# Swapping two VectorE steps in the tile loop of a mixture-of-experts kernel: the hidden residual before the input residual

## The chip, the cores and the metric

One NeuronCore of a Trainium2 chip. The metric is device time in microseconds of one execution. A "row" below is a line of a view of the profiled execution.

## The reference

Input `x` is (8, 512, 256) in fp32. Each token is layer-normalised over its 256 features, normalised over the 512 time steps of its sequence, and modulated by a gamma and beta made from a subject embedding. Then comes a mixture of eight experts with the two best chosen per token:

```python
probs = softmax(h_flat @ router_w)
gates, idx = top_k(probs, 2);  gates = gates / gates.sum(-1)
combine = zeros((N, E)).at[arange(N)[:, None], idx].add(gates)
hid  = relu(einsum('nd,edf->nef', h_flat, exp_w1) + exp_b1)   # 256 -> 1024, 8 experts
eout = einsum('nef,efd->ned', hid, exp_w2) + exp_b2           # 1024 -> 256
y    = einsum('ned,ne->nd', eout, combine)
return x + y
```

N is 4096 tokens, so there are 8192 pairs of token and expert.

## The kernel before, in words

The kernel has a first phase (to about 120 us) that makes the modulated rows, the router's choice, and the table that sorts the pairs by expert. It also splits every expert weight into an fp16 high part (`whi`) and an fp16 rest (`wlo`), both kept on chip. The second phase, which the change touches, goes over 71 tiles of 128 pairs; all pairs of a tile belong to one expert. Everything is ordered by semaphores written by hand; each engine runs its instructions in the order of its own program. The loops are unrolled, except for some of the first phase.

For tile t the work goes like this:

- GpSimd gathers the 128 rows (`gather`, L384) and, at the end, scatters the result with an add (`scatter`, L393).
- TensorE transposes the gathered rows into PSUM bank 4 (`tile_transpose`, L657).
- ScalarE writes the high fp16 part of the transposed tile (`tile_hi`, L531) and signals `s_hi`. VectorE then writes the rest, bank minus high part (`tile_lo`, L1004), and signals `s_lo`. The two are the right-hand operands of the first product.
- TensorE makes the hidden layer in two halves of 512 features (`products`, L691). Each 128-feature block takes six matmuls: high by high, high by rest, rest by high, for two halves of the 256 inputs.
- ScalarE applies bias and relu to a half (`relu`, L524, four instructions) and signals `s_relu`. VectorE copies it to fp16 (`split_hi`, L1010) and then writes the rest (`split_lo`, L1015), which signals `s_split`. These are the left-hand operands of the second product.
- TensorE makes the second product (L698), three matmuls per block of 128 features, with one half of `products` behind the first product.
- VectorE adds the expert's bias (`bias_y`, L1020), ScalarE multiplies by the gate (`gate_y`, L538).

Beside that VectorE finds out which token stands in each slot of tile t + 3 (`tokens_compare`, `tokens_count`, `tokens_place`, `tokens_index`, L974 to L996) from a small product of TensorE (`slot_table`, L647), and prepares the operand of the one for tile t + 4 (`slot_steps`, L968).

TensorE's step t is `products(0, ...)`: first half of tile t with the second product of the second half of tile t - 2. Then `tile_transpose(t + 1)`, `slot_table(t + 3)`, and `products(1, ...)`: second half of tile t with the second product of the first half of tile t - 1. In front of a `products` call stand its waits, all before its first weight load:

```python
if t is not None and half == 0:
    pe.wait_ge(s_lo, t + 1)                    # L666, tile_lo(t)
if ty is not None:
    pe.wait_ge(s_split, 2 * ty + yhalf + 1)    # L668, split_lo of one or two tiles before
if t is not None and t > 0:
    pe.wait_ge(s_relu, 2 * t + half - 1)       # L671, the hidden bank is free
```

The weights' place on chip depends on the tile's expert, a number that is only known at run time. So the addresses are formed in registers, by register instructions that L682 and L684 (`pe.lower_ap`) put between these waits and the first weight load of each block. The expert numbers come into registers by a load from SBUF, on TensorE for eight tiles at a time, on VectorE and ScalarE for four (`experts`, L205 to L209).

VectorE's step t is, in order: `gate(t)`, `bias_y(t - 2)`, which waits for TensorE's step t to end its `products(0, ...)`, `slot_steps(t + 4)`, `split_hi` of the first half, `tokens_compare(t + 3)`, `tile_lo(t + 1)`, `split_lo` of the first half, `tokens_count`, `split_hi` of the second half, which waits for the relu of that half, `tokens_place`, `split_lo` of the second half, `tokens_index`. `split_lo` waits for its own `split_hi` through the counter `s_dv`.

Of the kernel before, what the change touches and what calls it, by code (L numbers as in the profile page):

```python
# [51 lines left out]
def moe_kernel(nc, x, ids, ln_g, ln_b, subj_emb, hyp_w1, hyp_b1, hyp_w2, hyp_b2, sty_w1, sty_b1,  # L52
# [13 lines left out]
    with ExitStack() as ctx:  # L66
# [672 lines left out]
        def _(ve):  # L739
# [117 lines left out]
            with ve.Fori(1, B // 2) as g:  # L857
                for par in range(2):
                    b = g * 2 + par
                    at = g * (2 * L) + (par - 2) * L + 8  # L860
# [9 lines left out]
            at = (B - 2) * L + 8  # L870
# [93 lines left out]
            def slot_steps(t, par):  # L964


                for h in range(NH):
                    ins = V.tensor_scalar(step16[:, par, h, :], slotrow, stcol[:, h:h + 1], cst[:, bass.ds(t + C_NEGT, 1)],  # L968
                                          ALU.subtract, ALU.is_ge)
                ins.then_inc(s_step, 1)  # L970
# [3 lines left out]
            def tokens_compare(t, par):  # L974
                ve.wait_ge(s_tab, t + 1)
                V.tensor_scalar(junk, bk_tab[:, 0:P], cst[:, bass.ds(t + C_SLOTCOL, 1)], None, ALU.is_le).then_inc(s_dv, 1)
                V.tensor_tensor_reduce(rj[:, :], bk_tab[:, P:P + 2], cst[:, C_TOK2:C_TOK2 + 2], 1.0, 0.0,
                                       ALU.mult, ALU.add, rt[:, par, 1:2]).then_inc(s_dv, 1)

            def tokens_count(par, done):  # L980
                ve.wait_ge(s_dv, done)
                V.tensor_reduce(rt[:, par, 0:1], junk, AX_X, ALU.add).then_inc(s_dv, 1)

            def tokens_place(par, done):
                ve.wait_ge(s_dv, done)
                V.tensor_scalar(rt[:, par, 2:3], rt[:, par, 0:1], float(P), qcol, ALU.is_ge, ALU.mult)
                V.scalar_tensor_tensor(out=rt[:, par, 3:4], in0=rt[:, par, 0:1], scalar=float(JB), in1=rt[:, par, 1:2],
                                       op0=ALU.mult, op1=ALU.add).then_inc(s_dv, 1)

            def tokens_index(t, par, done):  # L990

                if isinstance(t, int) and t == 2:
                    ve.wait_ge(s_gh[par], 16)
                ve.wait_ge(s_dv, done)
                V.tensor_tensor(idxg[par][:, :], rt[:, par, 2:3], rt[:, par, 3:4], ALU.add)
                V.tensor_tensor(tok[:, bass.ds(t, 1)], rt[:, par, 2:3], rt[:, par, 3:4], ALU.add).then_inc(s_tok, 1)  # L996

            def gate(t, par, e):

                V.tensor_copy(gates[:, bass.ds(t, 1)], hg[:, par, bass.ds(e + D, 1)]).then_inc(s_gate, 1)  # L1000

            def tile_lo(t, par):
                ve.wait_ge(s_hi, t + 1)
                V.tensor_tensor(hTlo[:, par, :], bk_g[:, 0:D], hThi[:, par, :], ALU.subtract).then_inc(s_lo, 1)  # L1004

            def split_hi(t, par, half):

                ve.wait_ge(s_relu, 2 * t + half + 1)
                a, b = half * 512, half * 512 + 512
                V.tensor_copy(hidhi[:, par, a:b], hid32[:, par, a:b]).then_inc(s_dv, 1)  # L1010

            def split_lo(par, half, done):
                a, b = half * 512, half * 512 + 512
                ve.wait_ge(s_dv, done)
                V.tensor_tensor(hidlo[:, par, a:b], hid32[:, par, a:b], hidhi[:, par, a:b], ALU.subtract).then_inc(s_split, 1)  # L1015

            def bias_y(t, par, e):

                ve.wait_ge(s_ym, 2 * t + 2)
                V.scalar_tensor_tensor(out=ysum[:, par, :], in0=bk_y[par][:, 0:D], scalar=1.0 / WSCALE,  # L1020
                                       in1=b2row[:, bass.ds(e * D, D)], op0=ALU.mult, op1=ALU.add).then_inc(s_ys, 1)
# [11 lines left out]
            at = links_batches  # L1033
# [17 lines left out]
            def step(t, par, at, e, e_y):  # L1051
                def tile(u):
                    return not isinstance(u, int) or 0 <= u < TILES

                other, tokens = 1 - par, tile(t + 3)
                gate(t, par, e)
                if tile(t - 2):
                    bias_y(t - 2, par, e_y)
                if tile(t + 4):
                    slot_steps(t + 4, par)  # L1060
                split_hi(t, par, 0)
                if tokens:
                    tokens_compare(t + 3, other)
                if tile(t + 1):
                    tile_lo(t + 1, other)
                split_lo(par, 0, at + 1)
                n = 1
                if tokens:
                    tokens_count(other, at + 3)
                    n = 4  # L1070
                split_hi(t, par, 1)
                if tokens:
                    tokens_place(other, at + 4)
                split_lo(par, 1, at + n + 1)
                if tokens:
                    tokens_index(t + 3, other, at + 6)
                return 6 if tokens else 2

            for t in range(TILES):
                if t % 4 == 0:  # L1080
                    es = experts(ve, t)
                at += step(t, t % 2, at, es[2 + t % 4], es[t % 4])
# [50 lines left out]
```

## Time and profile before

| | us |
|---|---|
| median of 3 runs | 544.19 (543.89 to 544.44) |
| the profiled execution | 544.19 |
| its span (first to last instruction) | 542.5 |
| TensorE busy | 465.7 (86% of the span) |
| VectorE busy | 399.0 (74%) |
| ScalarE busy | 290.7 (54%) |
| GpSimd busy | 280.5 (52%) |

In the rows PE is TensorE's matmuls, PEld its weight loads, PEldq the sequencer that feeds them, DVE is VectorE, ACT is ScalarE, POOL is GpSimd. All starts are us from the start of the span. A row of the timeline can hold several neighbouring instructions of one line (x4), and a VectorE row can begin a little before the one ahead of it ends, since its instructions overlap at their edges. In square brackets stands how long the engine was idle before, and what released it; "issue" means that no semaphore of another engine explains it.

### The profile page before, as it was taken

The page shows a single profiled execution, that of the slowest core. Times are in us where ns is not written, and L with a number is a line of the kernel's source. Part 1 is how long each engine was busy: PE and PEld are TensorE (multiplying, and loading weights), DVE is VectorE, ACT ScalarE, POOL GpSimd, SP SyncE. Part 2 cuts the span into 40 slices and gives each one's busy share as a digit, 9 for nine tenths or more (in the row PEclk, how much of TensorE's full clock was granted, in tenths as well). Part 3 has the DMA queues.
Part 4 walks back from the last instruction along what each step waited for, and adds up shares of the span by engine and source line. Part 5 has one row for each costly group of instructions (what it writes and reads, how often), then busy time and mean ns, then how long its engine had stood idle before and what let it go on. Part 6 is the DMA issues. An engine that isn't in the chain of part 4 may idle for free.

```text
span 542.5 us, 16211 instructions
## 1 busy us (share of the span) xinstructions
PE 465.7 (86%) x5671; PEld 437.9 (81%) x5671; DVE 399.0 (74%) x1488; ACT 290.7 (54%) x819; POOL 280.5 (52%) x426
## 2 busy tenths in 40 slices
PE   1357666707999999999999999999999999999990
PEld 1356656606999999999999999999999999999990
DVE  3688998897677787777777777777777777877650
ACT  2879877703555455554555545555555554555540
POOL 5032223545465566565665556565556556665542
PEclk9999999999999999999999999999999999999997
DMA  8989996241232322323223232232322323223221
GB/s 270 342 310 323 343 357 213 45 130 29 36 50 50 52 48 48 49 52 51 47 47 51 52 51 47 47 51 51 51 46 48 51 49 53 45 49 51 50 32 19
DMA packets 36417, 51.36 MB, mean 95 GB/s; under 512 B 7804, under 2 KB 29718, under 8 KB 36214
## 3 DMA queue, kind: packets, MB, share of 16 engines
q0 software_dynamic: 16128, 27.59, 25.9%
q1 hardware_dynamic: 20214, 22.78, 12.9%
q8 instruction: 47, 0.77, 0.6%
q14 instruction: 28, 0.23, 0.1%
HBM read 32.24 MB, written 18.11 MB: 93 GB/s over the span
## 4 chain that ended last, share of the span: by engine, by line
PE 76%; DVE 9%; issue 5%; DMA 4%; ACT 2%; POOL 2%; DVEq 0%; POOLq 0%; ACTq 0%
PE bank L691 34%; PE bank L698 33%; PE bank L657 3%; DMA out_rows<-xs 2%; PE bank L647 1%; PE bank L586 1%; DMA xs<-h_rows,idxg 1%; PE bank L567 1%; ACT whi L474 1%; DVE wlo L852 1%; POOL out_rows L401 1%; DMA xs<-in_x 1%; POOL hT L319 1%; DVE xn L950 1%; PE bank L577 1%
## 5 line engine op out<-in xcount | busy, mean ns | idle before, releaser
L698 PE MATMUL bank<-whi,stage 128*128 x1136 | 276.9, 273 | 0.0
L524 ACT ACTIVATE hT<-bank,vcol 128x128 f32<-128x128 f32 x568 | 162.4, 368 | 194.1 <-PE bank L691 194.0
L691 PE MATMUL bank<-xn,whi 128*128 128x128 f16 x2272 | 220.3, 220 | 2.2 <-DVE xn L1004 1.1
L691 PEld LDWEIGHTS bank<-xn,whi 128*128 x2272 | 171.6, 98 | 15.7 <-issue 4.8
L691 PE MATMUL bank<-xn,wlo 128*128 128x128 f16 x1136 | 156.7, 220 | 0.0
L698 PE MATMUL bank<-wlo,stage 128*128 x568 | 154.8, 273 | 0.0
L401 POOL DMA_INDIRECT out_rows<-xs,idxs x71 | 119.4, 1681 | 24.3 <-issue 24.3
L1010 DVE CAST stage<-hT 128x512 f16<-128x512 f32 x142 | 62.0, 437 | 75.6 <-ACT hT L524 61.0
L698 PEld LDWEIGHTS bank<-whi,stage 128*128 128x128 f16 x1136 | 111.1, 98 | 6.6
L298 POOL TENSOR_TENSOR held_gp<-zero 1x1 f32<-1x1 f32 x150 | 36.2, 241 | 133.5 <-DVE tok L996 100.7
L1015 DVE TENSOR_TENSOR stage<-hT,stage 128x512 f16<-128x512 f32 x142 | 96.9, 682 | 0.1
L390 POOL DMA_INDIRECT xs<-h_rows,idxg x71 | 71.0, 1000 | 35.0 <-issue 33.3
L691 PEld LDWEIGHTS bank<-xn,wlo 128*128 x1136 | 87.7, 98 | 0.0
L698 PEld LDWEIGHTS bank<-wlo,stage 128*128 128x128 f16 x568 | 55.6, 98 | 0.1
L1020 DVE SCALAR_TENSOR_TENSOR xn<-bank,hrow 128x256 f32<-128x256 f32 x71 | 30.2, 425 | 20.9 <-PE bank L698 20.9
L968 DVE TENSOR_SCALAR xn<-cst,stcol 128x128 f16<-128x128 f32 x142 | 42.3, 340 | 0.0
L577 PE MATMUL bank<-cst,hT 128*128 128x128 f32 x64 | 15.7, 426 | 29.5 <-POOL hT L319 28.2
L538 ACT ACTIVATE xs<-xn,gates 128x256 f32<-128x256 f32 x71 | 37.8, 532 | 3.1 <-DVE xn L1020 3.1
L577 PEld LDWEIGHTS bank<-cst,hT 128*128 128x128 f32 x64 | 12.7, 226 | 32.3 <-POOL hT L319 22.0
L531 ACT ACTIVATE xn<-bank 128x256 f16<-128x256 f32 x71 | 28.4, 400 | 14.8 <-PE bank L657 14.8
L852 DVE SCALAR_TENSOR_TENSOR wlo<-stage,whi 128x2048 f32 (+1 forms) x14 | 32.0, 2290 | 1.1 <-ACT whi L474 0.4
L657 PE MATMUL bank<-cst,xs 128*128 128x128 f32 x142 | 27.7, 277 | 3.8 <-DMA xs<-h_rows,idxg 3.8
(145 smaller groups left out, 500.3 us busy)
## 6 DMA issues: line engine op xcount, KB each, us to landing
stage<-in_L_cond_exp_w SPq DMA_DIRECT2D x16, 1024.0 KB, 8.6
xs<-in_x POOLq DMA_DIRECT2D x8, 512.0 KB, 6.6
out_rows<-xs POOLq DMA_DIRECT2D x8, 512.0 KB, 7.8
h_rows<-hrow SPq DMA_DIRECT2D x8, 512.0 KB, 10.6
xs<-h_rows,idxg POOLq DMA_INDIRECT x71
out_rows<-xs,idxs POOLq DMA_INDIRECT x71
hrow<-in_L_cond_exp_b SPq DMA_DIRECT2D x1, 1024.0 KB, 4.7
cst<-in_consts SPq DMA_DIRECT2D x1, 243.5 KB
```

What stands on the lines that cost most here:

```text
L298: gp.tensor_tensor(held_gp[:, kind:kind + 1], zero[0:1, 0:1], zero[0:1, 0:1], ALU.add).then_inc(s_held[kind], 1)
L390: gp.indirect_dma_start(out=hg[:, par, :], out_offset=None, in_=h_dram, in_offset=bass.IndirectOffsetOnAxis(ap=idxg[par][:, 0:1], axis=0)) ...
L401: gp.indirect_dma_start(out=out, out_offset=bass.IndirectOffsetOnAxis(ap=idxs[par][:, 0:1], axis=0), in_=yout[:, par, :], in_offset=None, ...
L524: ins = nc.scalar.activation(hid32[:, par, c * P:(c + 1) * P], bk_hid[half][:, (c - 4 * half) * P:(c - 4 * half + 1) * P], ACT.Relu, bias= ...
L538: nc.scalar.activation(yout[:, par, :], ysum[:, par, :], ACT.Copy, scale=gates[:, bass.ds(t, 1)]).then_inc(s_yo, 1)
L657: ins = nc.tensor.transpose(bk_g[:, k * P:(k + 1) * P], hg[:, par, k * P:(k + 1) * P], ident)
L691: hid_ins = nc.tensor.matmul(o, lhs[w, k], h[:, par, k * P:(k + 1) * P], start=(n == 0), stop=(n == 3 * KD - 1))
L698: y_ins = nc.tensor.matmul(bk_y[par_y][:, 0:D], h[:, par_y, c * P:(c + 1) * P], rhs[w], start=(n == 0), stop=(n == 3 * FC - 1))
L852: V.scalar_tensor_tensor(out=wlo[:, bass.ds(at, UNIT)], in0=stage[:, slot, :], scalar=WSCALE, in1=whi[:, bass.ds(at, UNIT)], op0=ALU.mult, ...
L968: ins = V.tensor_scalar(step16[:, par, h, :], slotrow, stcol[:, h:h + 1], cst[:, bass.ds(t + C_NEGT, 1)], ALU.subtract, ALU.is_ge)
L1010: V.tensor_copy(hidhi[:, par, a:b], hid32[:, par, a:b]).then_inc(s_dv, 1)
L1015: V.tensor_tensor(hidlo[:, par, a:b], hid32[:, par, a:b], hidhi[:, par, a:b], ALU.subtract).then_inc(s_split, 1)
```

## The change

In VectorE's step the residual of the hidden first half (`split_lo`, 128 x 512, L1015) is issued ahead of the residual of the next tile's input (`tile_lo`, 128 x 256, L1004), and no longer behind it. No instruction is added, removed or resized, and no wait is changed.

```diff
                 split_hi(t, par, 0)
                 if tokens:
                     tokens_compare(t + 3, other)
+                split_lo(par, 0, at + 1)
                 if tile(t + 1):
                     tile_lo(t + 1, other)
-                split_lo(par, 0, at + 1)
                 n = 1
                 if tokens:
                     tokens_count(other, at + 3)
```

## Rows read from the trace of the kernel before

**Rows 1.** The page: busy time, share of the span and instructions of each engine.
```profile
PE 465.7 (86%) x5671; PEld 437.9 (81%) x5671; DVE 399.0 (74%) x1488; ACT 290.7 (54%) x819; POOL 280.5 (52%) x426
```
**Rows 2.** The page: shares of the chain that ended last, by engine.
```profile
PE 76%; DVE 9%; issue 5%; DMA 4%; ACT 2%; POOL 2%; DVEq 0%; POOLq 0%; ACTq 0%
```
**Rows 3.** Busy time by window: the tile loop (us, busy of each engine, clock, DMA).
```profile
183.52:500.25 316.73, 316.66 (x4258) 299.65 (x4256) 235.96 (x952) 165.61 (x560) 189.54 (x280) 1.00 0.30 49
```
**Rows 4.** Timeline of VectorE over one tile (start us, us, engine line operation).
```profile
314.03 0.42 DVE L1020 SCALAR_TENSOR_TENSOR xn<-bank,hrow 128x256 f32<-128x256 f32 x1 [0.39 <-PE bank L698]
...
314.89 0.41 DVE L1010 CAST stage<-hT 128x512 f16<-128x512 f32 x1
...
315.57 0.41 DVE L1004 TENSOR_TENSOR xn<-bank,xn 128x256 f16<-128x256 f32 x1
315.90 0.67 DVE L1015 TENSOR_TENSOR stage<-hT,stage 128x512 f16<-128x512 f32 x1
316.50 0.27 DVE L982 TENSOR_REDUCE rt<-xn 128x1 f32<-128x128 f32 x1
```
**Rows 5.** Timeline of the weight loads over the same tile.
```profile
313.62 0.25 PEld L657 LDWEIGHTS bank<-cst,xs 128*128 128x128 f32 x2
...
316.60 0.32 PEld L691 LDWEIGHTS bank<-xn,whi 128*128 x4
...
319.25 0.25 PEld L657 LDWEIGHTS bank<-cst,xs 128*128 128x128 f32 x2
```
**Rows 6.** Timeline: weight loads of a tile with an idle stretch, VectorE behind it.
```profile
302.18 0.25 PEld L657 LDWEIGHTS bank<-cst,xs 128*128 128x128 f32 x2
...
305.43 0.23 PEld L691 LDWEIGHTS bank<-xn,whi 128*128 x4 [0.28 <-issue]
...
307.99 0.25 PEld L657 LDWEIGHTS bank<-cst,xs 128*128 128x128 f32 x2
...
308.52 0.42 DVE L1020 SCALAR_TENSOR_TENSOR xn<-bank,hrow 128x256 f32<-128x256 f32 x1
```
**Rows 7.** Lines L682 and L684, window 315.99 to 316.20: duration ns, first and last start.
```profile
L682 PEldq FUSED_REGOPS  x1: 74/74/74, 316.0 to 316.0; - x1
L684 PEldq ALU_OP  x1: 32/32/32, 316.1 to 316.1; - x1
```
**Rows 8.** Loop's start: timeline, L671 and L682 in windows at 130.5 and 130.7.
```profile
130.20 0.42 DVE L1004 TENSOR_TENSOR xn<-bank,xn 128x256 f16<-128x256 f32 x1
L671 PEldq EVENT_SEMAPHORE  x1: 1909/1909/1909, 128.7 to 128.7; - x1
L682 PEldq FUSED_REGOPS  x1: 69/69/69, 130.7 to 130.7; - x1
130.83 0.11 PEld L691 LDWEIGHTS bank<-xn,whi 128*128 x2 [1.11 <-issue]
```
**Rows 9.** Timeline of the first phase: a weight load at a fixed address behind VectorE.
```profile
16.13 0.22 DVE L824 TENSOR_SCALAR sT<-bank,vcol 64x8 f32<-64x8 f32 x1 [0.47 <-PE bank L602]
16.40 0.28 PEld L605 LDWEIGHTS bank<-sT,hrow 64*128 64x128 f32 x1 [0.41 <-DVE sT L824]
```
**Rows 10.** Line L207, whole run: loads of expert numbers (duration ns min/median/max).
```profile
L207 DVEq TENSOR_LOAD <-etile x18: 805/1139/1166, 127.7 to 510.8; - x18
L207 PEldq TENSOR_LOAD <-etile x9: 1071/1083/1260, 122.8 to 485.0; - x9
```
**Rows 11.** Timeline of a tile behind VectorE's load of expert numbers.
```profile
285.28 0.25 PEld L657 LDWEIGHTS bank<-cst,xs 128*128 128x128 f32 x2
...
285.98 0.42 DVE L1020 SCALAR_TENSOR_TENSOR xn<-bank,hrow 128x256 f32<-128x256 f32 x1
...
287.51 0.41 DVE L1004 TENSOR_TENSOR xn<-bank,xn 128x256 f16<-128x256 f32 x1
```

## The prediction

> **What bounds the kernel now.** I read the page's busy shares first, then the chain, then a window over the tile loop, and last the timeline of single tiles. TensorE is busy 86% of the span and VectorE 74% [rows 1]; TensorE makes 76% of the chain that ended last, VectorE 9% [rows 2]. In the tile loop TensorE is busy 316.66 of 316.73 us, with the full clock granted [rows 3]. So there the period of a tile is TensorE's own: 319.25 - 313.62 = 5.63 us [rows 5]. A change on VectorE can win nothing there; it costs something as soon as one of its results comes later than TensorE asks for it. Two results matter, the two that change places.
>
> I count from the start *a* of the tile's transpose loads (L657, 313.62). TensorE's second half of the tile before ends, and the next first half begins, at 316.60 = *a* + 2.98 (the weight load; it is taken in early, behind a matmul still running) [rows 5]. Where the load itself came late, the next *a* followed 307.99 - 305.43 = 2.56 us behind it [rows 6]. A load that starts up to *a* + 5.63 - 2.56 = *a* + 3.07 therefore costs nothing, and each us behind that point is a us of the period.
>
> **The step that is moved back: tile_lo.** It runs from 315.57 to 315.98 (0.41 us) and ends at *a* + 2.36 [rows 4]. With split_lo ahead of it, it starts later by what split_lo takes of the engine, from its start to that of the next instruction: 316.50 - 315.90 = 0.60 us [rows 4]. Nothing ahead of the pair moves, and split_lo does not stall in its new place: its split_hi ended at 315.30 and it would start at 315.57 [rows 4]. So tile_lo ends at *a* + 2.96. It seems to be in time by 0.11 us; what decides is how long TensorE takes from there to its weight load.
>
> That is not the bare signal. Behind the wait stand the register instructions that form the weight addresses. The trace shows them: TensorE's sequencer starts the one of L682 (74 ns) just after 316.0, when tile_lo has ended at 315.98, and the one of L684 (32 ns) at 316.1 [rows 7, 4]. So the sequencer already stands at this wait today, ahead of its engine, and the addresses are made while earlier matmuls still run. Release to start about 0.04, 74 ns, a step of about 0.04, 32 ns, and about 0.06 from the last register instruction to the load: 0.25 us. The only place where the load itself waited for tile_lo bears it out: tile_lo ended at 130.20 + 0.42 = 130.62, the sequencer's wait of 1909 ns ended with it, one register instruction of 69 ns followed, and the load started at 130.83: 0.21 us, with one register instruction where the loop has two [rows 8]. Bounds: a load at a fixed address came 16.40 - 16.35 = 0.05 us behind VectorE's end [rows 9]; above, 0.21 plus the second instruction and a gap as long again as the first, 0.30 to 0.35. I take 0.25, nearest to rows 7 and 8.
>
> The stall of a plain tile: 2.96 + 0.25 - 3.07 = **0.14 us**.
>
> **Tiles next to a load of expert numbers.** VectorE loads them every four tiles, 18 times, TensorE every eight, 9 times [rows 10].
> - Behind VectorE's load, bias_y starts at 285.98 = *a* + 0.70 where a plain tile has 314.03 = *a* + 0.41 [rows 11, 4]. That delay hangs on the end of TensorE's second half, and so shrinks by the 0.14 that *a* itself has moved: 0.15 is left, and the stall is 0.14 + 0.15 = 0.29 us. Eight such tiles.
> - Where TensorE has its own load, its weight load is already late, 305.43 = *a* + 3.25 [rows 6]. tile_lo's end at *a* + 2.96 falls inside that, so nothing is added. Eight tiles. In the tile behind each, bias_y starts at 308.52 = *a* + 0.53 [rows 6], 0.12 later than in a plain tile; *a* has not moved further than today, so the stall is 0.14 + 0.12 = 0.26.
>
> **Sum** over the 66 steady tiles from 138 to 511 us: 42 x 0.14 = 5.9; 8 x 0.29 = 2.3; 8 x 0.26 = 2.1; 8 x 0. Together 10.3 us. The first tiles wait for gathers and the last ones have slack; nothing for them.
>
> **The step that is moved forward: split_lo.** It ends 0.34 us sooner (the 315.57 to 315.90 of tile_lo). Its reader is `products(1, ...)` of the next TensorE step, over 5 us later, so the gain is hidden whole. The four instructions behind the pair (tokens_count and on) keep their place, since the pair takes as long as before. Queued behind TensorE's wait are the whole of its loop and through it relu, bias_y and the gathers; they slide with *a* and have no fixed appointment. ScalarE and GpSimd are half idle [rows 1]. The clock was at its upper level, 2.4 GHz, throughout the loop [rows 3], and also around the idle 0.28 us before a late load; gaps of 0.14 should not lower it. If they did, every matmul would pay; I give that to the rival that is worse.
>
> The profiled execution took 544.19 us, the median of the runs; its span is 542.5, with 1.7 us around it that the change leaves alone. Forecast: 544.2 + 10.3 = **554.5 us** (+1.9%). By release times of 0.20 and 0.30: 42 x 0.09 + 2.3 + 8 x 0.21 = 7.8 and 42 x 0.19 + 2.3 + 8 x 0.31 = 12.8, so 552.0 to 557.0 (the 2.3 stays, as the stall ahead of it takes back what the release adds).
>
> **Rivals.**
> - *The release costs the bare signal, 0.05 us.* Then a plain tile loads at *a* + 3.01, ahead of 3.07, and pays nothing; the eight late ones pay 0.70 + (2.96 - 0.41) + 0.05 - 3.07 = 0.23, those behind TensorE's own load 0.06: 2.3 us, so 546.5. For it: the fixed-address load [rows 9]. Against it: the register instructions run behind tile_lo's end today [rows 7], and 0.21 was seen [rows 8]. The Trainium skill, "Perfetto Trace Analysis", Tensor Engine Instruction, says that a matmul or weight load is pushed into a wait queue and waits there while the sequencer goes on to decode; by that rule addresses would be ready at the release, and the sum would be this rival's 546.5. The rows disagree for this wait. 13 in 100.
> - *The sequencer, once held back, does not get ahead again,* and the register instructions between the first blocks (0.07 to 0.12 us each, at least one more per tile) come to stand open too, or the clock falls: 59 tiles x 0.12 = 7 us more, 561. Against it: behind the late load of rows 6 the half took its 2.56 us. 8 in 100.
> - *No change.* tile_lo's delay is hidden because the load may come later than *a* + 3.07, or the order on VectorE costs less than 0.60: 544.2. It decides if delay and release together stay under 0.71. Against it: 0.60 + 0.21. 6 in 100.
> - *Faster.* The idle stretches before the load at *a* + 3.25 would be waits for split_lo and not for the expert numbers, and go when it signals 0.34 sooner. Price: 8 or 9 x 0.18 (3.25 - 3.07) = 1.5 us, so 542.7. It would need TensorE to reach the wait for `s_split` before split_lo ends; it asks for a result of a tile or more before, and the stretches come every eighth tile, like TensorE's load of 1083 ns [rows 10]. 5 in 100.
>
> **Numbers.** The forecast has 68 in 100. The range reaches down to the bare signal's case, 546, and up to 558 (a release of 0.32); outside are the worse rival and the two without a loss, 19 in 100. The forecast's own range is 552.0 to 557.0. Three runs lie within 0.3 us of each other, so I call under 0.2% (1.1 us) no change: slower 0.68 + 0.13 + 0.08 = 0.89, same 0.06, faster 0.05.
>
> **What the changed profile would show.** tile_lo (L1004) starting at *a* + 2.55 and ending at *a* + 2.96; split_lo of the first half ahead of it with unchanged 0.67 us; before the first L691 load of each tile an idle of about 0.14 us; that load about 0.25 us behind tile_lo's end; a period of 5.77 in plain tiles, 5.92 in the eight late ones, 5.89 behind TensorE's loads of expert numbers, 5.81 at these loads, as now; all else in the loop unchanged relative to *a*. Wrong would be: a load at 0.05 behind tile_lo, a period of 5.63, open gaps at other blocks, a lower clock, or tile_lo starting earlier than *a* + 2.5.

## The result and the profile after

The changed kernel takes 557.84 us (median of 4 runs, 557.31 to 559.39) against 544.04 us before: ratio 1.026, 95% interval 1.0241 to 1.0279, so 13.8 us slower. Forecast were 10.3 us and 554.5 us, from a sum that holds one cost; the runs below show two. The profiled execution took 561.23 us.

Busy time by window over the tile loop, from the third transpose load to the last, of the changed kernel (stretch, length, then busy time of TensorE, weight loads, VectorE, ScalarE, GpSimd, and the clock granted):

```profile
136.20:534.29 398.09, 392.85 (x5169) 359.67 (x5167) 287.84 (x1143) 201.08 (x679) 238.45 (x337) 1.00 0.29 47
```

And the same stretch of the kernel before:

```profile
132.68:517.04 384.36, 384.27 (x5166) 363.75 (x5166) 284.66 (x1144) 200.43 (x679) 227.56 (x337) 1.00 0.30 49
```

The loop is 398.09 - 384.36 = 13.7 us longer. Before, TensorE was idle in it for 0.1 us, now for 5.2. (TensorE's busy time grew too, from 384.27 to 392.85 us for the same matmuls, so most of the lost time stands in the records of matmuls and not between them: the lengthening is read from the length of the stretch, not from the busy time.) The granted clock stays at 1.00, the upper level. The further 3.5 us of this one execution stand ahead of the loop, which begins at 136.20 and not at 132.68; the run "again" below shows that they are not the change's.

The wait that was forecast is there. VectorE in the tile from 299.9 on, changed kernel, timeline:

```profile
300.43 0.42 DVE L1020 SCALAR_TENSOR_TENSOR xn<-bank,hrow 128x256 f32<-128x256 f32 x1 [0.68 <-PE bank L698]
...
301.28 0.52 DVE L1010 CAST stage<-hT 128x512 f16<-128x512 f32 x1
...
302.04 0.68 DVE L1015 TENSOR_TENSOR stage<-hT,stage 128x512 f16<-128x512 f32 x1
302.65 0.41 DVE L1004 TENSOR_TENSOR xn<-bank,xn 128x256 f16<-128x256 f32 x1
```

And the weight loads around it:

```profile
300.01 0.25 PEld L657 LDWEIGHTS bank<-cst,xs 128*128 128x128 f32 x2
...
303.29 0.24 PEld L691 LDWEIGHTS bank<-xn,whi 128*128 x4 [0.31 <-issue]
...
305.86 0.25 PEld L657 LDWEIGHTS bank<-cst,xs 128*128 128x128 f32 x2
```

split_lo (L1015) now runs ahead of tile_lo (L1004), which starts 0.61 us behind it and ends at 303.06. The weight load follows at 303.29, 0.23 later, and the next transpose 305.86 - 303.29 = 2.57 us behind that; [rows 6] had 2.56. In front of the load, [rows 5] had no idle time, and here it is 0.31.

What was not forecast is in the first half of the same tile: split_hi (L1010) takes 0.52 us, where [rows 4] had 0.41, and everything behind it is late by that much. One tile on it is worse, and GpSimd shows why. VectorE, changed kernel:

```profile
307.13 0.67 DVE L1010 CAST stage<-hT 128x512 f16<-128x512 f32 x1
```

GpSimd in both tiles, and the weight load of the second:

```profile
300.56 0.99 POOL L390 DMA_INDIRECT xs<-h_rows,idxg  x1 [0.49 <-issue]
...
306.56 0.99 POOL L390 DMA_INDIRECT xs<-h_rows,idxg  x1 [0.49 <-issue]
...
309.29 0.24 PEld L691 LDWEIGHTS bank<-xn,whi 128*128 x4 [0.46 <-issue]
```

The gather's instruction (L390) ends at 307.55, 0.42 behind the start of split_hi, and split_hi takes 0.67. In the tile before, the gather ended at 301.55, 0.27 behind it, and split_hi took 0.52. In both, split_hi ends 0.25 us behind the gather's end. That is how a cast of 0.42 looks that is held up until another instruction has ended. I counted this over the first-half casts of the 69 tiles that have a gather near them. In the kernel before, the gather's end falls 0.15 to 0.46 us behind split_hi's start ("the stretch" below) in 2 tiles, and both casts are long (0.5 us or more). In the changed one it falls there in 30 tiles, and 26 are long; the other four take 0.43 to 0.49. Outside the stretch no first-half cast of either kernel is longer than 0.43. (Some casts of second halves, which have no gather near them, take up to 0.61 us as well, but in both kernels: 9 of 0.5 us or more before, 5 after. They are not what changed.)

Why now? The gather is released by the end of VectorE's step, by `s_tok` and `s_gate`, and that step ends with the half of TensorE that lies *before* its new wait. split_hi of the next first half hangs on *a*, which lies *behind* the wait. With a wait of 0.13 us between the two, the gather slides 0.13 us towards the front of split_hi: from a start 0.43 ahead of it (314.46 against the 314.89 of [rows 4]) to one 0.56 or 0.57 ahead of it (306.56 against 307.13). GpSimd in the kernel before:

```profile
314.46 0.99 POOL L390 DMA_INDIRECT xs<-h_rows,idxg  x1 [0.50 <-issue]
```

The gather of the tile at 300.01 lies behind a longer wait (the period ahead of it was 5.92 us, 0.29 above 5.63) and started 301.28 - 300.56 = 0.72 ahead, which is 0.43 + 0.29.

### The profile page after: what moved, and what is told of

It reads as the page before. It is cut to its first block, busy times and chain, and to the rows that moved or that the text cites. A ratio compares the mean times of both kernels' runs of the same rounds, so it can differ in the third digit from the quotient of the medians.

```text
span 559.5 us, 16211 instructions
## 1 busy us (share of the span) xinstructions
PE 473.8 (85%) x5671; PEld 433.5 (77%) x5671; DVE 402.1 (72%) x1488; ACT 291.3 (52%) x819; POOL 293.4 (52%) x426
## 4 chain that ended last, share of the span: by engine, by line
PE 75%; DMA 8%; issue 6%; DVE 5%; POOL 3%; ACT 2%; POOLq 0%; DVEq 0%; ACTq 0%
PE bank L691 35%; PE bank L698 32%; DMA out_rows<-xs 6%; PE bank L657 3%; PE bank L586 2%; POOL hT L319 2%; PE bank L647 1%; PE bank L577 1%; POOL out_rows L401 1%; DVE xn L950 1%; DMA xs<-in_x 1%; PE bank L567 1%; DMA out_rows<-xs,idxs 1%; DVE wlo L852 1%; DMA xs<-h_rows,idxg 1%
## 5 line engine op out<-in xcount | busy, mean ns | idle before, releaser
L691 PEld LDWEIGHTS bank<-xn,whi 128*128 x2272 | 167.2, 98 | 34.3 <-issue 24.5
L401 POOL DMA_INDIRECT out_rows<-xs,idxs x71 | 115.5, 1627 | 20.1 <-issue 20.1
L1010 DVE CAST stage<-hT 128x512 f16<-128x512 f32 x142 | 65.6, 462 | 74.0 <-ACT hT L524 56.5
L298 POOL TENSOR_TENSOR held_gp<-zero 1x1 f32<-1x1 f32 x150 | 41.4, 276 | 138.4 <-DVE tok L996 104.4
L1015 DVE TENSOR_TENSOR stage<-hT,stage 128x512 f16<-128x512 f32 x142 | 97.0, 683 | 0.2
L390 POOL DMA_INDIRECT xs<-h_rows,idxg x71 | 72.6, 1023 | 35.0 <-issue 33.3
L586 PEld LDWEIGHTS bank<-rw,hT 128*128 128x128 f32 x128 | 28.1, 333 | 4.1 <-POOL hT L319 4.1
```

The costliest lines, as they stand in the source:

```text
L298: gp.tensor_tensor(held_gp[:, kind:kind + 1], zero[0:1, 0:1], zero[0:1, 0:1], ALU.add).then_inc(s_held[kind], 1)
L390: gp.indirect_dma_start(out=hg[:, par, :], out_offset=None, in_=h_dram, in_offset=bass.IndirectOffsetOnAxis(ap=idxg[par][:, 0:1], axis=0)) ...
L401: gp.indirect_dma_start(out=out, out_offset=bass.IndirectOffsetOnAxis(ap=idxs[par][:, 0:1], axis=0), in_=yout[:, par, :], in_offset=None, ...
L586: ins = nc.tensor.matmul(bk_log[par][:, j * E:(j + 1) * E], hT[:, par, k * T + j * P:k * T + (j + 1) * P], rw[:, k * E:(k + 1) * E], start ...
L691: hid_ins = nc.tensor.matmul(o, lhs[w, k], h[:, par, k * P:(k + 1) * P], start=(n == 0), stop=(n == 3 * KD - 1))
```

## The experiments

**again.** The changed kernel, unaltered.

> The changed kernel unaltered, for a second profile. Theory P (port): 17 us more in the profiled execution than before it are 13.7 in the tile loop and 3.5 ahead of it; the 3.5 are not the change's, so a second profile has another first phase (loop's first transpose load between 132 and 137 us) and again about 13 to 14 us more in the loop; split_hi of the first half is again 0.5 to 0.69 us in 25 to 40 tiles, and just in those in which the gather on GpSimd ends 0.17 to 0.45 us behind split_hi's start. Rival S (the first phase belongs to the change): it starts at 136 again, and the loop is the same. Time by both 557 to 559.

Measured: 558.04 us (557.56 to 558.39). The profiled execution took 558.39. Its loop, first transpose load to last as above:

```profile
132.77:531.00 398.23, 393.01 (x5170) 359.63 (x5167) 287.90 (x1143) 201.08 (x679) 235.55 (x337) 1.00 0.29 47
```

The loop begins at 132.77, as in the kernel before, and is 13.9 us longer. So the 3.5 us ahead of it are not the change's, and a loop that is 13.7 to 13.9 us longer is the whole of the 13.8 us between the medians. 30 gathers end in the stretch and 26 casts are long again.

**addr_first.** TensorE's three waits at the head of a half, put behind the register instructions that form its first addresses.

```diff
-                if t is not None and half == 0:
-                    pe.wait_ge(s_lo, t + 1)
-                if ty is not None:
-                    pe.wait_ge(s_split, 2 * ty + yhalf + 1)
-                if t is not None and t > 0:
...
-                    pe.wait_ge(s_relu, 2 * t + half - 1)
...
+                    if i == 0:
+                        if t is not None and half == 0:
+                            pe.wait_ge(s_lo, t + 1)
+                        if ty is not None:
+                            pe.wait_ge(s_split, 2 * ty + yhalf + 1)
+                        if t is not None and t > 0:
+                            pe.wait_ge(s_relu, 2 * t + half - 1)
```

> The changed kernel, with TensorE's weight addresses of the first block formed ahead of its waits and no longer behind them. Theory A (0.17 of the 0.23 us from tile_lo's end to the weight load are register instructions): the load starts 0.05 to 0.1 us behind tile_lo, plain tiles take 5.63 to 5.65, only tiles behind VectorE's loads of expert numbers pay, and with a few long split_hi the time is 546 to 549. Rival B (the 0.23 are the signal's way and TensorE's start whatever stands behind the wait): 557 to 558, unchanged.

Measured: 547.35 us, ratio to before 1.0081 (1.0052 to 1.0109); loop 387.89 us, 3.5 longer than before and no longer 13.7. A plain tile, VectorE:

```profile
232.21 0.68 DVE L1015 TENSOR_TENSOR stage<-hT,stage 128x512 f16<-128x512 f32 x1
232.81 0.41 DVE L1004 TENSOR_TENSOR xn<-bank,xn 128x256 f16<-128x256 f32 x1
```

And the weight loads of the same tile:

```profile
230.27 0.25 PEld L657 LDWEIGHTS bank<-cst,xs 128*128 128x128 f32 x2
...
233.28 0.29 PEld L691 LDWEIGHTS bank<-xn,whi 128*128 x4
...
235.90 0.25 PEld L657 LDWEIGHTS bank<-cst,xs 128*128 128x128 f32 x2
```

tile_lo ends at 233.22 and the load starts 0.06 behind it, at *a* + 3.01. The period is 5.63. The order on VectorE is the changed one; only what stands behind TensorE's wait is different. So 0.17 of the 0.23 us are register instructions. In most tiles nothing slides any more, and most of the collisions are gone too: 8 gathers end in the stretch, and their 8 casts are long. Rival B is out.

**gather_late, gather_late5 and its control.** Idle GpSimd operations in front of each gather, two or five, with counters of their own; the five also in the kernel before.

```diff
-                carry(t, 0)
+                [carry(t, k) for k in (3, 4, 5, 6, 7, 0)]
```

> The changed kernel, with two idle GpSimd operations more in front of each gather. Theory P: split_hi is held up while the gather's end falls into it; the gather ends 0.4 us or more later relative to split_hi, behind it, so every split_hi of a first half takes 0.42 again, plain tiles take 5.76, and the time falls to 554 to 555, which is the sum of the prediction. Rival R (the long split_hi comes from the later order on VectorE or from TensorE's reads, not from the gather): 557 to 559 as before, long split_hi in some 30 tiles.

> The changed kernel, with five idle GpSimd operations in front of each gather. Two of them moved the gather by only 0.07 us, since 0.2 of the sequencer's 0.49 us behind them fell away; five should move it by about 0.4, so that in a plain tile it starts 0.16 us ahead of split_hi and ends 0.84 behind its start. Theory P (the gather's end inside split_hi holds split_hi up): hardly a long split_hi, the loop 9 to 10 us longer than before instead of 13.7, 553 to 554.5 us. Rival R (the long ones have another cause): 15 to 30 long, 556 to 558.

> The control: the same five operations in the kernel before the change. If 0.4 us of delay are free for the gathers, 543.9 to 544.5 us and no wait of the transposes for rows; if not, slower, and the run above has to be read with this loss taken off.

Measured with two: 557.55 us, outside the 554 to 555 of my theory and inside the rival's time; but 17 gathers that end in the stretch, and 16 long casts, not the "some 30" of the rival. The timeline shows that the two operations had moved the gather by only 0.07 us, as part of the 0.49 us between the last operation and the gather ran beside them. So this was no test of the theory. With five, the edit did what it should. GpSimd in a plain tile of gather_late5:

```profile
302.46 0.91 POOL L298 TENSOR_TENSOR held_gp<-zero 1x1 f32<-1x1 f32 x6 [1.04 <-DVE tok L996]
303.52 1.00 POOL L390 DMA_INDIRECT xs<-h_rows,idxg  x1 [0.15 <-issue]
```

VectorE beside it:

```profile
303.70 0.41 DVE L1010 CAST stage<-hT 128x512 f16<-128x512 f32 x1
```

The gather starts 0.18 ahead of split_hi and ends 0.82 behind its start; split_hi takes 0.41. No gather ends in the stretch in any tile and no first-half cast is longer than 0.48 (10 of them take 0.48, each with a gather that begins 0.02 to 0.03 behind its start). The loop:

```profile
134.76:527.93 393.17, 392.29 (x5166) 359.76 (x5167) 283.88 (x1141) 199.78 (x676) 289.62 (x671) 1.00 0.29 48
```

It is 8.8 us longer than before and 4.9 shorter than in the changed kernel. Its time is 555.44 us (554.68 to 559.13), 1 us above what I expected and 11.8 above the 543.64 of the kernel before, measured beside it. Its loop begins 2.1 us later than before (134.76 against 132.68). The control shows a loss of its own: 547.9 us against 543.64, with a loop that begins 2.1 us later too and is 2.85 us longer, since in three tiles the rows came late (an idle time of about 1 us at L657 before each); gather_late5's own profile has none of these behind its start. I rest the 8.8 us on the loop of that one profile, not on its time.

**gather_waits and its control.** Each gather waits for the split_hi that it would collide with, in the changed kernel and in the one before.

```diff
                     gp.wait_ge(s_gate, t - 1)
+                    gp.wait_ge(s_dv, 76 + 6 * (t - 2) + 1)
                 carry(t, 0)
```

> The changed kernel, with each gather waiting for the split_hi of the first half of VectorE's step two tiles ahead, so that no gather can end inside it. Theory P (two costs: the wait at TensorE and a split_hi held up by a gather that ends in it): no long split_hi at all, plain tiles 5.76, tiles behind VectorE's loads 5.9, the loop 9.3 us longer than before instead of 13.7, 553.3 to 554.5 us. Rival R (long split_hi has another cause and the gather's end only goes with it): some 15 to 30 stay long, 556 to 558. Rival Q (the rows come too late for their transpose): TensorE waits for the gather's DMA at L657, over 558.

> The control: the same wait in front of each gather, in the kernel before the change. All theories but Q: no change, 543.9 to 544.5, as TensorE has no stall there. Rival Q: slower, by what the rows are late; then the run above can't be read.

Measured: 562.09 us and, for the control, 560.88 us. Rival Q held: the gather is now too late for its rows, and the times can't be used. The profile says one thing: no gather ends in the stretch, and only one first-half cast, at 364.35 and with no gather near, takes over 0.43 us (0.52). The loop, 399.02 us, can't be split into shares. Six waits of the transposes for rows take 1.03 + 0.84 + 1.29 + 1.22 + 0.87 + 0.80 = 6.05 of it, and 393.0 would be left, close to gather_late5. But the tile behind each such wait took 5.58 to 5.59 us where its neighbours took 5.79, so the waits cost less than they last; and the control's loop is 398.69 us, 14.3 longer than before, with waits for rows of some 16 us. So this is no second measurement of the 8.8.

**index_early.** tokens_index ahead of split_lo of the second half, in the changed kernel.

```diff
-                split_lo(par, 1, at + n + 1)
                 if tokens:
                     tokens_index(t + 3, other, at + 6)
+                split_lo(par, 1, at + n + 1)
```

> The changed kernel, with tokens_index ahead of split_lo of the second half, so that the gather is released about 0.6 us sooner. Theory P: the gather ends before split_hi of the first half starts (about -0.1 us against +0.43), split_hi is 0.42 everywhere, 554 to 555.5 us: the same end as by the later gather, from the other side. Rival R: 557 to 559. Rival Q (gathers only need to be late, because something waits for the rows): slower or same as the changed kernel.

Measured: 556.26 us (555.49 to 557.31), 1 to 2 us under the changed kernel. But not for the reason I gave. The gather did not move forward by 0.6: it also waits for `gate` (`s_gate`), which still runs behind split_lo. VectorE in a plain tile:

```profile
190.14 0.68 DVE L1015 TENSOR_TENSOR stage<-hT,stage 128x512 f16<-128x512 f32 x1
190.75 0.15 DVE L1000 COPY gates<-xs 128x1 f32 x1
...
192.14 0.41 DVE L1010 CAST stage<-hT 128x512 f16<-128x512 f32 x1
```

GpSimd beside it:

```profile
191.70 0.99 POOL L390 DMA_INDIRECT xs<-h_rows,idxg  x1 [0.48 <-issue]
```

The gather starts 0.44 ahead of split_hi: 0.12 *later* than in the changed kernel. Gate is its last releaser in both kernels, and gate itself now starts later: 1.40 us behind the start of the second half's split_hi, where the changed kernel has 1.27. The gather ends behind the cast in most tiles. 15 gathers end in the stretch, 14 casts are long. In all runs with 15 or more such gathers most of their casts are long: 26 of 30, 26 of 30, 16 of 17, 14 of 15.

**count_first.** The kernel before, with tokens_count and not split_lo ahead of tile_lo.

```diff
+                n = 1
+                if tokens:
+                    tokens_count(other, at + 3)
+                    n = 4
                 if tile(t + 1):
                     tile_lo(t + 1, other)
                 split_lo(par, 0, at + 1)
```

> The kernel before, with tokens_count (and no split_lo) put ahead of tile_lo. tile_lo then ends 0.2 to 0.3 us later, at 2.6 to 2.7 behind the transpose's load, and its weight load could start at 2.85 to 2.9, ahead of the 3.07 from which it costs. Threshold theory: no change, 543.9 to 544.6. Rival (every delay of tile_lo is paid, 66 tiles by 0.2 to 0.3): 555 to 560.

Measured: 544.81 us, ratio 1.0019 (0.9995 to 1.0043), 0.2 above my bound; loop 385.01 us, 0.65 longer. tile_lo ends 2.67 us behind the transpose load (at 299.74, with 297.07), and the period is 5.64. VectorE there:

```profile
299.13 0.29 DVE L982 TENSOR_REDUCE rt<-xn 128x1 f32<-128x128 f32 x1
299.33 0.41 DVE L1004 TENSOR_TENSOR xn<-bank,xn 128x256 f16<-128x256 f32 x1
```

A delay of 0.3 us in every tile cost 0.65 us in all, where each delay paid would have cost about 20. Two thirds of the 0.65 lie in two tiles, those at 234.68 and 461.21, which took 5.86 and 5.85 us: they have the long first-half casts (0.69 and 0.54) that the kernel before has too, without cost there. The threshold is real: a delay is free up to 3.07 - 2.36 - 0.23 = 0.48 us, and split_lo takes 0.60.

**load_four, twice.** TensorE's expert numbers for four tiles at a time, in the kernel before.

```diff
-                if t % 8 == 0:
-                    es = experts(pe, t, 8)
-                step(t, t % 2, es[t % 8:][:3])
+                if t % 4 == 0:
+                    es = experts(pe, t, 4)
+                step(t, t % 2, es[t % 4:][:3])
```

> The kernel before, with TensorE's expert numbers loaded for four tiles at a time instead of eight (18 loads of 6 values instead of 9 of 10). Theory: the load of 10 values takes 1.08 us, more than the sequencer's lead, and leaves 0.19 us idle 8 times; the load of 6 values took 0.75 us on ScalarE and fits into the lead, so 542.3 to 542.9. Rival: the load's time is the same for 6 values on TensorE (VectorE's takes 1.14): 17 gaps of 0.19, 545.8.

> TensorE's expert numbers loaded four tiles at a time in the kernel before, once more, to narrow the interval of the time: 1.2 to 1.6 us faster than before by the loop of its first profile (382.92 against 384.36 us); rival: the first phase's scatter hides it, no difference.

Measured: 542.36 us, ratio 0.9982 (0.9958 to 1.0005), and again 542.11 us, ratio 0.9972 (0.9957 to 0.9986). The loops are 382.92 and 382.91 us, 1.44 shorter than before; no tile takes 5.8 us any more. Line L207, whole run of load_four:

```profile
L207 PEldq TENSOR_LOAD <-etile x18: 814/820/1007, 121.7 to 505.2; - x18
```

A load of 6 values takes 0.82 us where one of 10 took 1.08 [rows 10], and that fits into the sequencer's lead. This is the version that beats both kernels: by 1.44 us against the one before in the loop of either profile, and by 1.5 in the second pair of medians (542.11 against 543.64); the interval of the first pair reaches to no difference.

## Why the prediction was right and wrong

- *The period is TensorE's own, and a load up to a + 3.07 is free:* held. 0.3 us of delay were free (count_first), and loads late by more were followed by 2.57 us.
- *tile_lo is 0.60 us later and ends at a + 2.96:* held where split_hi is not held up. gather_late5 has 304.97 + 0.41 = 305.38 with *a* at 302.43, which is 2.95. Where split_hi is held up, tile_lo is late by that as well.
- *The release takes 0.25 us, with the register instructions behind the wait:* the mechanism was right, the size 0.02 too high. It is 0.23 in nearly every tile, and 0.06 with the addresses formed ahead (addr_first). The rival of the bare signal gave 546.5 for that case and addr_first measured 547.35. The Trainium skill, "Perfetto Trace Analysis", Tensor Engine Instruction, puts the semaphore wait of a matmul or weight load into a queue behind the sequencer. The trace of addr_first agrees: there the weight load itself carries the wait, and starts 0.06 us behind tile_lo. In the changed kernel the wait is carried by the register instruction of L682 and not by the load: there the sequencer itself waited, and the load came at 0.23. A plain tile takes 5.76, where 5.77 was forecast.
- *Tiles behind VectorE's load pay 0.29, those behind TensorE's 0.26:* too much for most. Where no cast is held up long (gather_late5), the eight tiles behind VectorE's loads take 5.76 to 5.80 us, a stall of 0.13 to 0.17, and seven of the eight behind TensorE's take 5.76 to 5.77, a stall of 0.13. The 0.29 rested on a load of 1.14 us; in gather_late5 VectorE's loads mostly took 1.01. In the changed kernel three tiles behind a load of 1.14 to 1.15 us did take 5.92 to 5.94, as forecast. The eight tiles at TensorE's loads took 5.81 to 5.82 in six cases, as before. In all the loop of gather_late5 is 8.8 us longer, where the sum had 10.3; some 0.6 of the 8.8 are the ten casts of 0.48, so the waits alone are about 8.2.
- *All else in the loop slides with a; gathers have no fixed appointment:* this is the step that failed. I had seen that VectorE's load of expert numbers hangs on TensorE's second half and not on *a*, and took the shift of 0.14 off for it, but did not ask the same of the gather, which hangs on the same end. It moved 0.13 us against split_hi: the 0.43 us by which it started ahead became 0.56, and split_hi is then held up in many tiles. That is the cost that the sum put at nothing: 398.09 - 393.17 = 4.9 us of the loop, the difference between the changed kernel and gather_late5. Measured another way, the excess of the first-half casts over 0.42 us adds up to 4.8 us in the changed kernel, to 0.6 in gather_late5 and to 0.4 before. The split into 8.8 and 4.9 is good to about a us, since gather_late5 also shortened VectorE's loads. So the two misses partly cancelled: the waits came to 1.5 us less than the sum and the collisions to 4.9 more, and that the time lies only 0.8 us above the forecast's own range of 552.0 to 557.0, and inside the wider bound of 558, is luck. That bound stood for a release of 0.32 us, and the release is 0.23.
- *split_hi's duration of 0.41 carried over:* the same miss seen from VectorE. The kernel before already had two first-half casts of 0.69 and 0.54 among 69; a look at the longest of a group and not at its typical one would have asked why.
- *No gain from split_lo's earlier end; the clock keeps its level:* held, nothing in the loop waits for it, and the granted clock is 1.00.

What the cast and the gather contend for no row names. The traces show this much. In the changed kernel 29 gathers started 0.5 to 0.6 us ahead of split_hi. In 11 of them the gather took its 0.99 us and the cast was long; in the other 18 the cast took 0.42 us and the gather 1.06 to 1.11, so that it ended 0.53 to 0.55 behind the cast's start, outside the stretch. (Counting by the gather's end, as above, thus leaves out the meetings that the gather lost.) 20 more started earlier, and 15 of those casts were long. In the kernel before only 2 gathers started 0.5 us or more ahead. One that left the cast alone, of the changed kernel:

```profile
207.57 1.11 POOL L390 DMA_INDIRECT xs<-h_rows,idxg  x1 [0.48 <-issue]
```

It started 0.56 ahead, while the one at 306.56, 0.57 ahead, took its 0.99 and held the cast up. It stays open what decides between them.

The Trainium skill, "SBUF — State Buffer", section "SBUF: two separate sides", says that VectorE in a mode that uses two ports and GpSimd take a shared port pair as an exclusive lock, which whoever starts first holds for a whole instruction, and that GpSimd needs it to write its DMA's descriptors. The traces agree that one of the two gives way. They do not agree with a lock over the whole of the gather's instruction: in 58 tiles of the kernel before the cast lies wholly inside the gather (314.89 to 315.30 inside 314.46 to 315.45) and neither is longer than elsewhere, so only the last part of the gather can be in question. Nor does the first to start always win: the gathers of 1.06 to 1.11 us had started first. Whether the cast runs in such a mode is not shown; a kernel with the cast in a form that needs one port was not tried.

## What to carry to other kernels

Read what a delay costs from the consumer's deadline, and include what stands *behind* its wait: here addresses that are formed behind a semaphore wait cost 0.17 us per tile as soon as the wait is the last one, and forming them ahead of it took back 10 of the 14 us, the collisions that the wait had caused among them. When a new wait goes into a loop, sort the other instructions by the side of the wait on which their releaser lies: the two groups move against each other, and what had run one behind the other may collide. A load of run-time numbers on the bound engine should be shorter than that sequencer's lead: here one of 1.08 us left TensorE 0.18 us late every eighth tile, and one of 0.82 us did not.

## What the runs showed of the hardware

- A 128x512 cast of fp32 to fp16 on VectorE took 0.41 to 0.43 us in most tiles, and up to 0.69 when a GpSimd gather instruction ended 0.15 to 0.46 us behind its start. A long one then ended 0.24 to 0.31 us behind the gather.
- The same cast wholly inside a running gather instruction left both at their usual 0.42 and 0.99 us, in 58 tiles of the kernel before.
- GpSimd pays as well: the gather instruction took 1.06 to 1.11 us, not 0.99, in 18 tiles of the changed kernel, and the copy of 128x1 behind it, 0.20 us in nearly all tiles before, took 0.28 to 0.70 in 40 of 71. What the longest of these copies met stays open.
- From tile_lo's end to the weight load it was 0.23 us with a register instruction carrying the wait, 0.06 with the weight load carrying it.
- TensorE's load of expert numbers took 1.08 us for 10 values and 0.82 for 6.
